# A graph layer on eight cores: the direct tiles' weighing moved ahead of the tile loop, and the columns loaded in four transfers

## The chip, the cores and the metric

The kernel runs on the 8 cores of one Trainium2 chip, the same program on each with other data. The metric is the device time of the slowest core in microseconds. Three runs of the kernel before gave 159.57, 160.41 and 160.51 us; the median is 160.41.

## The reference

A graph convolution over N = 4096 nodes with 256 features, f32. The adjacency is sparse (33,143 ones), and its rows have to be summed whole.

```python
h = relu(layernorm(x))                      # no scale or shift
A = adj + eye(N);  deg = A.sum(axis=1)
dinv = where(deg > 0, rsqrt(deg), 0)
A = A * dinv[:, None] * dinv[None, :]
R = h[:2048] @ weightr;  D = h[2048:] @ weightd
out = x + leaky_relu(A @ concat([R, D]) + bias, 0.01)
```

## The kernel before, in words

Each core owns 512 nodes (4 tiles of 128) and needs the other 3584 as 28 tiles. It loads its own 512 columns of all 32 tiles (`adjT`, 8 MB). A node matters to the core only where its part of `adjT` is not zero; only such nodes' rows of x and adj (17 KB each) are gathered, since their degrees need the whole row.

**SP** issues the plain loads in this order: own x, x of the held tiles, own columns (1 MB), seven chunks of four tiles' columns (1 MB each), weights, bias.

**DVE** finds for each chunk which nodes are needed (`find_needed`, a 2.28 us reduce and three small ones), and later takes each gathered tile (`take_tile`: statistics, its part of the row sum, rectify), turns sums into scales for pairs of tiles, and computes the own tiles' scales at tile 6.

**POOL** issues one gather per tile into a ring of six slots (`slots`). The first waits for chunk 4's landing. The gather of tile t waits until ACT (`act_summed`) and DVE (`dve_taken`) are through with tile t - 6. Tiles 4, 12, 20 and 24 are steered: the rows go to the DMA engines that have least to do, from a list that DVE makes (`list_rows`) out of PE's `steer`.

**ACT** sums 2176 of the 4096 columns of each row (`sum_tile`), takes roots, and scales the rectified rows of a pair of tiles two tiles later (`scale_pair`).

**PE** first adds up all columns of `adjT` (`column_sums`, 64 matmuls of 512 columns), then adds each tile into `z_ps` (`add_tile`, four matmuls, after ACT's scaling), the own tiles too (`add_own`), and at `turn_degree` turns a steered tile's sums back to its nodes' order, for which DVE waits (`read_degree`). The four last tiles, 24 to 27, are direct: their rows are transposed (`turn_direct`), weighed with the weights (`weigh_direct`) while there is time, and added at the end. Each weighing is a handshake with ACT: `copy_turned(n)` copies the transposed block out of PSUM for PE's weighing, and `copy_weighed(n)` the weighed block for DVE and for the next weighing. In the kernel before, PE does them after tiles 4, 6, 8, 10 and 12, and ACT copies at tiles 10, 12, 14, ... (there as `t - TURN_AFTER - 6`).

Everything stands in an order written out by hand: each engine executes its list in sequence and waits on semaphores.

The first half of the sum (tiles 0 to 13) is read from PSUM at `take_z(0)` on DVE, and PE weighs it in `weigh_first`. The end is the sums of tile 26 and of tile 27 (in three parts), scaling, the last four products, and the output.

Of the kernel before, what the change touches and what calls it, by code (L numbers as in the profile page):

```python
# [39 lines left out]
MASKS_FIRST = 6  # L40
NORM_DIRECT_AFTER = 4
OWN_COLUMNS_AFTER = 1
OPEN_AT = 4
# [13 lines left out]
OWN_ADDS_AFTER = (4, 6, 16, 18)  # L57
TURN_AFTER = 4
TAKE_FIRST_AT = 16
# [13 lines left out]
PE_STEER_AFTER = (1, 3, 6)  # L73
TURN_STEERED_BEFORE = (2, 10, 20)
# [6 lines left out]
def build_program():  # L81
# [15 lines left out]
    with ExitStack() as ctx:  # L97
# [74 lines left out]
        own_columns_in = sem("own_columns_in")  # L172
        columns_in = [sem(f"columns_in{k}") for k in range(OTHER_CHUNKS)]
# [8 lines left out]
        fetch_ready = sem("fetch_ready")  # L182
        lanes_ready = sem("lanes_ready")
# [53 lines left out]

        def row_of(t):
            return direct[:, HELD.index(t), :] if t in MIDS else g[:, t % BUFS, :]
# [6 lines left out]
        turned_block = deg_ps[:, 0:C]  # L246
        weighed_block = list_ps[:, 0:C]
# [19 lines left out]
        def _(pool):  # L267
# [26 lines left out]
            pool.wait_ge(columns_in[OPEN_AT], 16)  # L294
            for t in range(OTHERS):
                pool.wait_ge(fetch_ready, t + 1)
# [25 lines left out]
        def _(act):  # L322
# [42 lines left out]
            for t in range(DIRECT[0]):  # L365
# [44 lines left out]
        def _(dve):  # L410
# [10 lines left out]
            def find_needed(k):  # L421
                s = slice(k * CHUNK, (k + 1) * CHUNK)
                dve.wait_ge(columns_in[k], 16)
# [3 lines left out]
                nc.vector.tensor_scalar(fetch[:, s], picked[:, s], float(NONE), None,  # L427
                                        ALU.add).then_inc(fetch_ready, CHUNK)
# [180 lines left out]
            def add_self_loops():  # L609
                dve.wait_ge(own_columns_in, 16)  # L610
# [62 lines left out]
            for k in range(MASKS_FIRST):  # L673
# [10 lines left out]
            for t in range(DIRECT[0]):  # L684
                take_tile(t)
                if MASKS_FIRST + t < OTHER_CHUNKS:
                    find_needed(MASKS_FIRST + t)
# [34 lines left out]
            invert_direct(DIRECT[2])  # L722
            sum_last(0)
            scale_direct(2)
# [18 lines left out]
        def _(pe):  # L743
# [6 lines left out]
            def add_tile(t):  # L750
                pe.wait_ge(g_ready, t + 1)
                half = t // HALF
                first, last = t % HALF == 0, t in (HALF - 1, DIRECT[0] - 1)
# [51 lines left out]
            def add_own(o):  # L805
                pe.wait_ge(own_ready, o + 1)
                for k in range(KC):
                    pe.matmul(z_ps[:, o // OWN_HALF, k, :], g_own[:, o, k * P:(k + 1) * P], adjT[:, OTHERS + o, :],  # L808
                              start=False, stop=False)
# [49 lines left out]
            for k in range(OTHER_CHUNKS):  # L859
                pe.wait_ge(columns_in[k], 16)  # L860
                ins = column_sums(k * CHUNK, (k + 1) * CHUNK, k == 0, k == OTHER_CHUNKS - 1)
                if k == OWN_COLUMNS_AFTER:
# [93 lines left out]
```

## Time and profile before

| what | us |
|---|---|
| median of three runs | 160.41 |
| the profiled execution itself | 158.31 |
| its longest core spans (cores 3 and 5) | 156.2 |
| its other core spans | 153.2 to 155.6 |
| PE, DVE, ACT, POOL busy on core 5 | 118.0, 115.2, 87.2, 47.3 |

The span runs from the first to the last instruction of a core. The 16 DMA engines carry 46 MB into a core: 10.4 MB of plain loads and some 34 to 35 MB of gathered rows. All rows below are of core 5 unless they name another core; L numbers are lines of the kernel before.

### The profile page before, as it was taken

Reading aid. Unit: us, or ns where it says so; the run is one execution under the profiler, and the core shown is the slowest. Engines: PE = TensorE matmul, PEld = TensorE weight load, DVE = VectorE, ACT = ScalarE, POOL = GpSimd, SP = SyncE. Lnnn points to the kernel's source line nnn. Section 1 sums busy time; section 2 is a strip of 40 time slices with the busy share of each in tenths; the row PEclk is TensorE's granted clock in tenths of the full one; section 3 lists DMA queues with packets and bytes.
Section 4 is the critical chain, followed back from the end, with each engine's and each line's share of the span. In section 5 each row is a group of like instructions: output and inputs, shape, how many; then the busy total and the mean of one; then the engine's idle time right before and its main releaser. Section 6 shows DMA issues by size and latency. Waiting matters only on the chain.

```text
span 156.2 us, 1452 instructions; the slowest of 8 cores (153.2 to 156.2 us)
## 1 busy us (share of the span) xinstructions
PE 118.0 (76%) x344; PEld 53.9 (34%) x344; DVE 115.2 (74%) x415; ACT 87.2 (56%) x120; POOL 47.3 (30%) x51
## 2 busy tenths in 40 slices
PE   1000699999996619972999999599999949699850
PEld 1000112312112513521456556244654513458630
DVE  2459788599997999499999648448987086398863
ACT  4997000000373699664997993932968067757330
POOL 7996000374022244402276422012142700000000
PEclk9999999999999755899699999999999996999999
DMA  4999999999999999999999999999999999961003
GB/s 131 244 294 306 344 342 342 336 340 323 334 348 339 348 330 348 328 335 336 338 272 323 321 334 352 318 370 344 315 348 347 336 332 348 326 249 47 2 0 134
DMA packets 6138, 46.09 MB, mean 295 GB/s; under 512 B 2228, under 2 KB 2229, under 8 KB 3054
## 3 DMA queue, kind: packets, MB, share of 16 engines
q0 software_dynamic: 4256, 35.13, 66.6%
q1 hardware_dynamic: 1874, 10.88, 21.8%
q8 instruction: 2, 0.03, 0.1%
q14 instruction: 6, 0.05, 0.1%
HBM read 71.83 MB, written 0.52 MB: 463 GB/s over the span
## 4 chain that ended last, share of the span: by engine, by line
PE 43%; DMA 22%; DVE 16%; ACT 12%; issue 3%; SPq 1%; POOL 0%; DVEq 0%; POOLq 0%
PE z_ps L755 21%; DMA slots<-table,fetch 13%; DMA adjT<-columns 9%; PE deg_ps L746 8%; ACT slots L331 8%; PE z_ps L808 5%; DVE slots L484 3%; ACT g L352 2%; PE list_ps L843 2%; PE z_ps L812 1%; PE y_ps L812 1%; DVE own_rows L737 1%; ACT direct L352 1%; DVE own_rows L740 1%; PE deg_ps L833 1%
## 5 line engine op out<-in xcount | busy, mean ns | idle before, releaser
L331 ACT ACTIVATE slots<-slots 128x2176 f32<-128x2176 f32 (+3 forms) x30 | 56.4, 1881 | 33.4 <-DMA slots<-table,fetch 33.4
L755 PE MATMUL z_ps<-adjT,g 128*128 128x512 f32 x84 | 42.3, 644 | 4.6 <-ACT g L352 4.6
L308 POOL DMA_INDIRECT slots<-table,fetch x21 | 24.5, 1168 | 64.8 <-DVE spread L494 24.8
L746 PE MATMUL deg_ps<-adjT,ones 128*1 128x512 f32 x64 | 30.7, 639 | 12.7 <-DMA adjT<-columns 12.7
L484 DVE SCALAR_TENSOR_TENSOR slots<-slots 128x960 f32<-128x960 f32 (+3 forms) x26 | 27.9, 1072 | 0.1
L755 PEld LDWEIGHTS z_ps<-adjT,g 128*128 128x128 f32 x84 | 16.7, 208 | 23.4 <-issue 17.4
L746 PEld LDWEIGHTS deg_ps<-adjT,ones 128*1 128x1 f32 x64 | 5.4, 88 | 35.6 <-issue 22.5
L424 DVE TENSOR_REDUCE most<-adjT 128x4 f32<-128x2048 f32 x7 | 15.9, 2278 | 1.2 <-DMA adjT<-columns 1.2
L344 ACT ACTIVATE root<-inverse 128x2 f32<-128x2 f32 (+1 forms) x16 | 3.1, 197 | 17.6 <-DVE inverse L520 12.0
L755 PE MATMUL z_ps<-adjT,direct 128*128 128x512 f32 x12 | 8.1, 812 | 6.2 <-ACT direct L352 6.2
L326 ACT ACTIVATE slots<-ones 128x4352 f32<-128x4352 f32 x3 | 11.3, 3813 | 0.0
L292 POOL MEMSET slots<- 128x4352 f32 x3 | 11.0, 3717 | 0.0
L352 ACT ACTIVATE g<-g,c 128x256 f32<-128x256 f32 x21 | 9.6, 497 | 2.5 <-DVE c L540 2.5
L509 DVE BATCH_NORM_STATS2 stats<-slots 128x6 f32<-128x256 f32 x21 | 8.8, 420 | 1.0 <-DMA slots<-table,fetch 1.0
L490 DVE TENSOR_SCALAR g<-slots,meanvar 128x256 f32<-128x256 f32 x21 | 7.4, 353 | 0.7
L808 PE MATMUL z_ps<-adjT,own_rows 128*128 128x512 f32 x16 | 7.8, 613 | 0.0
L312 POOL DMA_INDIRECT slots<-adj_rows,fetch_listed x4 | 4.5, 1126 | 6.1 <-ACT slots L331 3.7
L660 DVE TENSOR_TENSOR z_sb<-z_ps,dinv_row 128x512 f32<-128x512 f32 x4 | 2.6, 683 | 4.5 <-PE z_ps L755 4.5
L852 PE MATMUL y_ps<-direct,adjT 128*128 128x256 f32 x16 | 4.3, 393 | 2.0 <-DVE direct L593 2.0
L755 PEld LDWEIGHTS z_ps<-adjT,direct 128*128 128x128 f32 x12 | 2.5, 222 | 9.4 <-ACT direct L352 7.1
L331 ACT ACTIVATION_READ_ACCUMULATOR slots<-slots 128x1 f32 x30 | 5.7, 189 | 0.0
L843 PE MATMUL list_ps<-w_sb,relu_turned 128*128 128x256 f32 x16 | 4.2, 384 | 1.9 <-ACT relu_turned L359 1.9
(134 smaller groups left out, 148.9 us busy)
## 6 DMA issues: line engine op xcount, KB each, us to landing
adjT<-columns SPq DMA_DIRECT2D x7, 1024.0 KB, 20.7
adjT<-own_columns SPq DMA_DIRECT2D x1, 1024.0 KB, 11.4
direct<-x_direct SPq DMA_DIRECT2D x1, 896.0 KB, 8.2
xs<-x_own SPq DMA_DIRECT2D x1, 512.0 KB, 4.9
w_sb<-weights SPq DMA_DIRECT2D x1, 512.0 KB
out<-own_rows SPq DMA_DIRECT2D x2, 256.0 KB, 2.1
slots<-table,fetch POOLq DMA_INDIRECT x21, 15.7
slots<-adj_rows,fetch_listed POOLq DMA_INDIRECT x4, 17.4
```

The source lines that it names most:

```text
L292: nc.gpsimd.memset(slots[:, s, :], 0.0).then_inc(slot_cleared[s], 1)
L308: nc.gpsimd.indirect_dma_start(out=slots[:, t % RING, :], out_offset=None, in_=table[:, :], in_offset=at, bounds_check=len(TABLE_TILES) * ...
L326: nc.scalar.activation(slots[:, s, :], ones[:, 0:1].broadcast_to([P, ROW]), ACT.Copy, scale=0.0).then_inc(slot_cleared[s], 1)
L331: nc.scalar.activation(cols, cols, ACT.Copy, accum_out=sum_act[:, at:at + 1]).then_inc(act_summed, 1)
L352: nc.scalar.activation(row_of(t), row_of(t), ACT.Copy, scale=c[:, t:t + 1]).then_inc(g_ready, 1)
L424: step(nc.vector.tensor_reduce(most[:, s], adjT[:, s, :], AX_X, ALU.max, apply_absolute_value=True))
L484: return mark(nc.vector.scalar_tensor_tensor(out=left, in0=left, scalar=0.0, in1=right, op0=ALU.add, op1=ALU.add, accum_out=sum_dve[:, at: ...
L490: return nc.vector.tensor_scalar(g[:, t % BUFS, :], x_rows(t), meanvar[:, t, 0:1], 0.0, ALU.subtract, ALU.max)
L509: read = mark(nc.vector.bn_stats(stats[:, t, :], x_rows(t)))
L746: ins = pe.matmul(colsum_ps, ones[:, 0:1], adjT[:, t, :], start=(first and t == t0), stop=(last and t == t1 - 1))
L755: ins = pe.matmul(z_ps[:, half, k, :], row_of(t)[:, k * P:(k + 1) * P], adjT[:, t, :], start=first, stop=last)
L808: pe.matmul(z_ps[:, o // OWN_HALF, k, :], g_own[:, o, k * P:(k + 1) * P], adjT[:, OTHERS + o, :], start=False, stop=False)
```

## The change

Three things, each a table or a line of the hand-written order:

1. The columns are loaded in four transfers of eight tiles (2 MB each): tiles 24 to 27 with the own ones first, then 0 to 7, 8 to 15, 16 to 23. `OPEN_AT = 2` waits for the third. Masks and column sums follow that order, so all seven masks stand ahead of tile 0; before, the last stood behind tile 0.
2. The turning and weighing of the direct tiles stands before and between tiles 0 to 3 on PE, in another PSUM tile, and ACT copies after tiles 2 to 6. The own tiles are added after tiles 3, 3, 7 and 9.
3. A steered tile's degree is turned before tiles 0, 8, 19 and 23 (was 2, 10, 20 and 23); `take_z(0)` stands at tile 17 (was 16); `scale_direct(2)` stands ahead of `sum_last(0)`.

```diff
-MASKS_FIRST = 6
+WIDE = 2 * CHUNK
+WIDE_FROM = (OTHER_CHUNKS - 1) * CHUNK, 0, WIDE, 2 * WIDE
+CHUNK_ORDER = (OTHER_CHUNKS - 1,) + tuple(range(OTHER_CHUNKS - 1))
-OPEN_AT = 4
+OPEN_AT = 2
-OWN_ADDS_AFTER = (4, 6, 16, 18)
-TURN_AFTER = 4
-TAKE_FIRST_AT = 16
+OWN_ADDS_AFTER = (3, 3, 7, 9)
+COPY_TURNED_FROM = 2
+TAKE_FIRST_AT = 17
-TURN_STEERED_BEFORE = (2, 10, 20)
+TURN_STEERED_BEFORE = (0, 8, 19, 23)
...
-        turned_block = deg_ps[:, 0:C]
-        weighed_block = list_ps[:, 0:C]
+        turned_block = z_ps[:, 1, 0, 0:C]
+        weighed_block = z_ps[:, 1, 1, 0:C]
...
-            sp.dma_start(adjT[:, OTHERS:, :], own_columns).then_inc(own_columns_in, 16)
-            for k in range(OTHER_CHUNKS):
-                sp.dma_start(adjT[:, k * CHUNK:(k + 1) * CHUNK, :], other_columns[k]).then_inc(columns_in[k], 16)
+            for w, t in enumerate(WIDE_FROM):
+                sp.dma_start(adjT[:, t:t + WIDE, :], wide_columns[w]).then_inc(wide_in[w], 16)
...
(ACT, in the loop over t, after the sum of tile t and the scaling of a pair)
-                n, odd = divmod(t - TURN_AFTER - 6, 2)
-                if not odd and 0 <= n - 1 < len(DIRECT):
+                n = t - COPY_TURNED_FROM
+                if 0 <= n - 1 < len(DIRECT):
                     copy_weighed(n - 1)
-                if not odd and 0 <= n < len(DIRECT):
+                if 0 <= n < len(DIRECT):
                     copy_turned(n)
...
(PE)
+            turn_direct(0)
             turn_own_degrees()
             steer(3)
+            for n in range(2):
+                weigh_direct(n)
+                turn_direct(n + 1)

             for t in range(DIRECT[0]):
                 if t in TURN_STEERED_BEFORE:
                     turn_degree(TURN_STEERED_BEFORE.index(t))
-                if t == DIRECT[0] - 1:
-                    turn_degree(3)
                 add_tile(t)
+                if t == 1:
+                    weigh_direct(2)
+                    turn_direct(3)
                 if t == SPREAD_AFTER:
+                    weigh_direct(3)
                     spread_dinv()
```

PE of the kernel before, from the last steering matmul to tile 4 (L755 adds a tile's two halves, L787 to L791 turn a degree, L833 turns and L843 weighs a direct tile, L808 adds an own tile):

```order
L778 MATMUL y_ps<-before,need 128x128
L755 MATMUL z_ps<-adjT,g 128x512 x4
L787 MATMUL y_ps<-ones,onehot 128x1
L789 MATMUL y_ps<-sum_act,onehot 128x1
L791 MATMUL y_ps<-sum_dve,onehot 128x1
L755 MATMUL z_ps<-adjT,g 128x512 x4
L802 MATMUL list_ps<-z_sb,ones 128x512
L755 MATMUL z_ps<-adjT,direct 128x512 x2
L808 MATMUL z_ps<-adjT,own_rows 128x512 x2
L833 MATMUL deg_ps<-ident,direct 128x128 x2
```

The same stretch of PE in the changed kernel (L785 steers, L852 weighs, L842 turns, L794 to L798 turn a degree, L762 adds a tile):

```order
L785 MATMUL y_ps<-before,need 128x128
L852 MATMUL z_ps<-w_sb,relu_turned 128x256 x2
L842 MATMUL z_ps<-ident,direct 128x128 x2
L852 MATMUL z_ps<-w_sb,relu_turned 128x256 x2
L842 MATMUL z_ps<-ident,direct 128x128 x2
L794 MATMUL y_ps<-ones,onehot 128x1
L796 MATMUL y_ps<-sum_act,onehot 128x1
L798 MATMUL y_ps<-sum_dve,onehot 128x1
L762 MATMUL z_ps<-adjT,g 128x512 x4
L852 MATMUL z_ps<-w_sb,relu_turned 128x256 x2
L842 MATMUL z_ps<-ident,direct 128x128 x2
L762 MATMUL z_ps<-adjT,g 128x512 x4
```

Behind the last row stand the fourth weighing, the spreading of the own scales and two own tiles. The first degree stands ahead of tile 0 now, and three weighings stand ahead of tile 2.

ACT of the changed kernel from the sum of tile 3 to the sum of tile 7 (L336 sums, L349 takes roots, L357 scales, L368 copies a weighed block, L364 a turned one; before, no copy stood here):

```order
L336 ACTIVATE slots,sum_act<-slots 128x2176
L349 ACTIVATE root<-inverse 128x2
L368 COPY direct<-z_ps 128x256
L364 COPY relu_turned<-z_ps 128x256
L336 ACTIVATE slots,sum_act<-slots 128x2176
L357 ACTIVATE g<-g,c 128x256 x2
L368 COPY direct<-z_ps 128x256
L364 COPY relu_turned<-z_ps 128x256
L336 ACTIVATE slots,sum_act<-slots 128x2176
```

```order
L368 COPY direct<-z_ps 128x256
L364 COPY relu_turned<-z_ps 128x256
L336 ACTIVATE slots,sum_act<-slots 128x2176
L357 ACTIVATE g<-g,c 128x256 x2
L368 COPY direct<-z_ps 128x256
L336 ACTIVATE slots,sum_act<-slots 128x2176
```

Each copy now stands between the sums of two tiles.

## Rows read from the trace of the kernel before

**Rows 1.** the page, parts 2 and 3: DMA engines in 40 slices; the plain loads' queue.

```profile
DMA  4999999999999999999999999999999999961003
...
q1 hardware_dynamic: 1874, 10.88, 21.8%
```

**Rows 2.** stretches of core 5: PE, PEld, DVE, ACT, POOL busy, granted clock, DMA share, GB/s.

```profile
0.00:70.00 70.00, 47.15 (x126) 15.76 (x126) 55.64 (x187) 33.62 (x32) 27.73 (x34) 0.90 0.97 319
70.00:74.00 4.00, 0.89 (x2) 0.57 (x3) 3.76 (x20) 1.45 (x3) 0.99 (x1) 0.96 0.89 280
74.00:78.00 4.00, 4.00 (x7) 1.54 (x6) 3.71 (x18) 4.00 (x7) 0.99 (x1) 0.61 0.72 247
78.00:82.00 4.00, 4.00 (x14) 2.08 (x13) 3.78 (x15) 3.84 (x8) 2.87 (x2) 1.00 0.95 307
86.00:126.00 40.00, 36.86 (x115) 19.30 (x113) 24.56 (x90) 24.59 (x39) 12.25 (x12) 1.00 1.00 339
```

**Rows 3.** line 312 on core 6: issue of tile 26's gather, and its time to landing.

```profile
L312 POOL DMA_INDIRECT slots<-adj_rows,fetch x1: 988/988/988, 118.2 to 118.2; - x1
...
DMA to landing us min/median/max: 21.4/21.4/21.4
```

**Rows 4.** timeline of core 5: start us, length us, instruction, count [idle before, what ended it].

```profile
103.88 1.29 DVE L660 TENSOR_TENSOR z_sb<-z_ps,dinv_row 128x512 f32<-128x512 f32 x2 [4.55 <-PE z_ps L755]
...
124.92 0.22 DVE L477 TENSOR_SCALAR degree<-deg_ps,inv_number 128x1 f32<-128x1 f32 x1 [4.24 <-PE deg_ps L791]
...
141.54 2.00 ACT L331 ACTIVATE slots<-slots 128x2176 f32<-128x2176 f32 x1
```

**Rows 5.** timeline of core 5, POOL: the gather of tile 13.

```profile
71.60 0.99 POOL L308 DMA_INDIRECT slots<-table,fetch  x1 [7.00 <-DVE spread L494]
```

**Rows 6.** timeline of core 5, ACT: the early tiles, and a copy.

```profile
55.16 0.19 ACT L344 ACTIVATE root<-inverse 128x2 f32<-128x2 f32 x1
...
57.25 0.89 ACT L352 ACTIVATE g<-g,c 128x256 f32<-128x256 f32 x2
...
63.03 2.00 ACT L331 ACTIVATE slots<-slots 128x2176 f32<-128x2176 f32 x1
...
72.55 0.51 ACT L352 ACTIVATE direct<-direct,c 128x256 f32<-128x256 f32 x1 [4.54 <-DVE c L540]
...
90.88 0.37 ACT L359 COPY relu_turned<-deg_ps 128x256 f32<-128x256 f32 x1
```

**Rows 7.** timeline of core 5, PE: last steering matmul, additions, one weighing, one turning.

```profile
54.62 0.27 PE L778 MATMUL y_ps<-before,need 128*128 128x128 bf16 x1
...
57.79 4.63 PE L755 MATMUL z_ps<-adjT,g 128*128 128x512 f32 x5 [2.90 <-ACT g L352]
...
64.72 3.68 PE L755 MATMUL z_ps<-adjT,g 128*128 128x512 f32 x8
...
83.95 1.03 PE L843 MATMUL list_ps<-w_sb,relu_turned 128*128 128x256 f32 x4
...
84.81 0.61 PE L833 MATMUL deg_ps<-ident,direct 128*128 128x128 f32 x4
```

**Rows 8.** two PE pauses of core 5, and the stretches around them as in Rows 2.

```profile
96.00:102.00 6.00, 4.05 (x13) 1.95 (x12) 2.77 (x12) 5.38 (x10) 1.78 (x2) 1.00 0.99 334
...
126.00:132.00 6.00, 4.85 (x8) 2.02 (x8) 4.71 (x18) 4.91 (x6) 0.00 (x0) 0.72 0.96 333
...
100.96 1.10 PE L843 MATMUL list_ps<-w_sb,relu_turned 128*128 128x256 f32 x4 [1.95 <-ACT relu_turned L359]
...
127.15 2.67 PE L755 MATMUL z_ps<-adjT,direct 128*128 128x512 f32 x4 [2.34 <-ACT direct L352]
```

**Rows 9.** the page, part 6: the output transfers: count, KB each, us to landing.

```profile
out<-own_rows SPq DMA_DIRECT2D x2, 256.0 KB, 2.1
```

**Rows 10.** timeline of core 5: the first column sum, and tile 2 on DVE.

```profile
15.69 12.14 PE L746 MATMUL deg_ps<-adjT,ones 128*1 128x512 f32 x24 [11.55 <-DMA adjT<-columns]
...
49.09 0.43 DVE L509 BATCH_NORM_STATS2 stats<-slots 128x6 f32<-128x256 f32 x1 [1.77 <-DMA slots<-table,fetch]
```

More of the change, by code:

```diff
@@ L292, in _ @@
                 nc.gpsimd.memset(slots[:, s, :], 0.0).then_inc(slot_cleared[s], 1)
-            pool.wait_ge(columns_in[OPEN_AT], 16)
+            pool.wait_ge(wide_in[OPEN_AT], 16)
             for t in range(OTHERS):
-                pool.wait_ge(fetch_ready, t + 1)
+                if t < DIRECT[0]:
+                    pool.wait_ge(fetch_ready, t + 1)
+                else:
+                    pool.wait_ge(fetch_direct_ready, 1)
                 if t < RING:
@@ L426, in find_needed @@
                                                     op0=ALU.is_gt, op1=ALU.mult))
-                nc.vector.tensor_scalar(fetch[:, s], picked[:, s], float(NONE), None,
-                                        ALU.add).then_inc(fetch_ready, CHUNK)
+                ins = nc.vector.tensor_scalar(fetch[:, s], picked[:, s], float(NONE), None, ALU.add)
+                if k < OTHER_CHUNKS - 1:
+                    ins.then_inc(fetch_ready, CHUNK)
+                else:
+                    ins.then_inc(fetch_direct_ready, 1)
                 mark(nc.vector.tensor_scalar(need[:, s], most[:, s], 0.0, None, ALU.is_gt))
@@ L672, in _ @@
             add_self_loops()
-            for k in range(MASKS_FIRST):
+            find_needed(OTHER_CHUNKS - 1)
+            for k in range(OTHER_CHUNKS - 1):
                 find_needed(k)
@@ L722, in _ @@
             invert_direct(DIRECT[2])
+            scale_direct(2)
             sum_last(0)
-            scale_direct(2)
             add_direct_sums(LAST)
@@ L752, in add_tile @@
                 half = t // HALF
-                first, last = t % HALF == 0, t in (HALF - 1, DIRECT[0] - 1)
+                first, last = t == 0, t in (HALF - 1, DIRECT[0] - 1)
                 for k in range(KC):
@@ L806, in add_own @@
                 pe.wait_ge(own_ready, o + 1)
+                if o == OWN_HALF:
+                    pe.wait_ge(weighed_copied, len(DIRECT))
                 for k in range(KC):
                     pe.matmul(z_ps[:, o // OWN_HALF, k, :], g_own[:, o, k * P:(k + 1) * P], adjT[:, OTHERS + o, :],
-                              start=False, stop=False)
+                              start=(o == OWN_HALF), stop=False)
             def weigh_block(half, b, k):
@@ L858, in _ @@
             spread_engines()
[L859 to L862, printed above, removed]
+            for k in CHUNK_ORDER:
+                pe.wait_ge(chunk_in(k), 16)
+                ins = column_sums(k * CHUNK, (k + 1) * CHUNK, k == CHUNK_ORDER[0], k == CHUNK_ORDER[-1])
+                if k == CHUNK_ORDER[0]:
                     pe.wait_ge(loops_added, OWN_TILES)
@@ L873, in _ @@
                     turn_degree(TURN_STEERED_BEFORE.index(t))
[L874 to L875 removed]
                 add_tile(t)
+                if t == 1:
+                    weigh_direct(2)
+                    turn_direct(3)
                 if t == SPREAD_AFTER:
+                    weigh_direct(3)
                     spread_dinv()
[L879 to L885 removed]
+                for o in range(OWN_TILES):
+                    if t == OWN_ADDS_AFTER[o]:
+                        add_own(o)
                 if t == WEIGH_FIRST_AFTER:
@@ L947 @@
             in_map[f"last{n}"] = np.ascontiguousarray(adj[last, a:b])
-        for k in range(OTHER_CHUNKS):
-            in_map[f"columns{k}"] = np.ascontiguousarray(adjT[:, k * CHUNK:(k + 1) * CHUNK])
+        for w, t in enumerate(WIDE_FROM):
+            in_map[f"columns{w}"] = np.ascontiguousarray(adjT[:, t:t + WIDE])
         in_maps.append(in_map)
```

30 lines of the change are left out of this document (10 added, 20 removed).

## The prediction

> **What bounds the kernel now.** I read the DMA engines' slices first [rows 1]: 9 from the second slice to the 35th, so transfers set the pace until about 140 us of the 156.2, with one dip near 74. The stretches show its depth [rows 2]: share 0.89 in 70 to 74 and 0.72 in 74 to 78, against 1.00 in 86 to 126. After the last landings only a tail of sums, scaling and output is left. Then I asked what a transfer waits for. POOL issued tile 13's gather at 71.60 after 7.00 idle [rows 5], until DVE was through with tile 7; ACT was done with that tile at 65.1 (63.03 and 2.0) [rows 6]. So in the dip a slot's release is what transfers wait for, and whoever holds slots there sets the DMA's end. The late timeline [rows 4] shows what else may be had: DVE stood 4.55 us for PE's tiles before reading the first half, and 4.24 us for a turned degree, so at the end the work runs behind the data. Core 6 has the latest of tile 26's landings: 118.2 and 21.4 make 139.6 [rows 3]. From the start of that tile's sum on ACT (141.54 on core 5) to the end of the span are 14.7 us [rows 4]. A core 6 that sums tile 26 as it lands would end at 139.6 and 14.7, which is 154.3, 1.9 us under the longest span. That is all the late edits can give while the DMA's end stays.
>
> **The columns.** The third transfer completes the same 24 tiles as chunk 4 did, so POOL opens at the same bytes, and packets of 8 KB or 16 KB keep the same total. PE starts its sums at 15.69 [rows 10], when 2 MB of columns are in; that is when the first transfer of now is in, and behind it PE is busy with 64 matmuls that begin with a slow few and then follow each other. DVE loses about 2.5 us waiting for the second transfer, and has one more mask ahead of tile 0 (2.3 us and three small instructions, about 2.75). It had 1.77 idle before tile 2 at 49.09 [rows 10], and the mask that stood behind tile 0 is gone from there. With these it is back in step at tile 2, give or take 0.5. Tiles 6 and 7 are gathered some us later, under transfers of tiles 2 to 5. I cost this edit at nothing, bounds -0.5 and +1; its cover is the full queue up to 60 us.
>
> **The weighing, and what is queued behind it.** This is where I part from the diff's idea. Both sides of the handshake are in order, and ACT's copies now stand ahead of its sums, on which the slots hang. I follow core 5.
> - Before, ACT went from the root at 55.16 straight to tile 4's sum at 55.25 [rows 6]. Now the first weighing must be done. PE steers until 54.89; four weighing matmuls take 0.86 at full clock (1.03 less the last one's drain) and a turning 0.45 [rows 7]. In this stretch the clock is low, so twice that: 56.6 and 57.5. A copy takes 0.37 [rows 6], a little less behind another; tile 4's sum starts at 57.8, 2.5 late.
> - Tile 4 is summed at 59.8, the pair scaled at 60.6 (0.89 with overlap [rows 6]), two copies, tile 5's sum from 61.1 to 63.1, roots 0.2.
> - The third weighing stands behind tiles 0 and 1. PE turns the first degree at 59.8 to 60.4, adds both (8 matmuls, 3.44 at full pace, by 3.68 with drain [rows 7]) until 63.85, weighs until 64.7, turns until 65.15. ACT waits 1.5, copies, and starts tile 6 at 65.5, where before it started tile 7 at 63.03.
> - Tile 6 is summed at 67.5 and the next pair scaled. The fourth copy waits for the fourth weighing, which stands behind tiles 2 and 3, which wait for just this scaling. PE starts at 67.95; 3.44 and 0.86 give 72.25. ACT stands still for 3.9 us, sums tile 7 from 72.5 and ends at 74.5, against 65.1.
> - PE pauses 2.8 us before tile 2. A pause of 2.34 was followed by a granted clock of 0.72 over 126 to 132, one of 1.95 by 1.00 over 96 to 102 [rows 8]; those levels are 1.2 and 2.4 GHz. At 2.8 the drop is the likelier; the low clock took PE's 8 matmuls to 0.86 each instead of 0.43 [rows 7], about 1.7 us more over the stretch it holds, and tile 7's sum ends at 76.2. [...]
>
> ACT had 4.54 us of slack before 72.55 [rows 6], which pays for its own lateness but not for the slots. POOL follows a release by 0.84 (70.76 to 71.60) [rows 5], so tile 13's gather is issued at 75.4, or 77.1 with the low clock, instead of 71.60. Tile 12's waits for tile 6's sum at 67.5 and goes at 68.3.
>
> **What that does to the DMA.** Counting the nodes with an edge to core 5's own in the reference's adjacency gives 690 rows or 12.0 MB for tiles 0 to 11, 1.1 MB for tile 12 and 0.9 for 13. The core had moved 319 GB/s x 70 us = 22.3 MB by 70; less 10.4 of plain loads (10.88 less the output's 0.52 [rows 1]) that is 12.0 MB gathered: nothing but tile 12 was left, which is why the dip begins there. By 78 it was 14.1 [rows 2]. Now tile 12 starts near 70 and is in at about 74 (13.1 MB), and the queue is empty until tile 13's rows start. The trace doesn't show that start; it lies between 1.0 after the issue (the instruction itself, 0.99 [rows 5]) and, as the nearest upper row, 2.1, a whole output transfer [rows 9]. I take 1.5: 76.9, or 78.6. By 78 that makes 13.4 MB, 0.7 short, 2.1 us at 339 GB/s [rows 2]; in the low-clock case 14.3 - 13.1 = 1.2 MB at 78.6, 3.6 us. Later gathers start thinner too (tile 14's at 78.0 or 79.7); I add 0.3. By the Trainium skill (DMA: Bandwidth & Descriptors, on the anatomy of a DMA) the fixed cost of one is about 2.0 us, completion included; if all of it came first, both would be 0.5 more. Nothing gives this back: behind the dip the engines ran at 1.00 already.
>
> **The late edits.** Tiles 0 to 13 are on PE's list with four weighings less behind tile 4 and two own tiles more, and DVE reads the first half a tile later, so the 4.55 goes. The third degree is turned before tile 19, behind 2 own tiles and a tile less (5.2 us), so the 4.24 goes to under 0.5. Then tile 26's landing is what the tail waits for. `scale_direct(2)` ahead of the last sums moves 1 us of DVE work, which was done before the final degree either way: 0 to +0.2.
>
> **Sum.** Core 6 ends at 154.3 + 2.4 = 156.7 with the clock kept, 154.3 + 3.9 = 158.2 with the low clock; core 5 is half a us behind it, so the slowest of eight likely has the low clock. Against 156.2 that is +2.0. The profiled execution took 158.31, 2.1 more than its span, so 160.3 on its scale; the runs' median is 160.41, again 2.1 higher, and a change adds there alike: **162.4**.
>
> **Rivals.**
> - *The clock is kept* on the slow cores: 160.41 + 0.5 = 160.9. The short first pause for it, the 2.8 us against.
> - *Faster: the dip does not deepen.* The first degree now stands ahead of tile 0, so DVE loses its stop there, and had ACT released tile 7 by 71 the queue would never be drier than before. Then only the late gain is left, up to 1.9: 158.5. It decides at tile 7's sum: before 71.2 this rival is right. For it, DVE alone held that slot in the trace; against it, the order of the fourth weighing, which needs PE to run tiles 2 and 3 before 69.
> - *Deeper:* if the low clock also covers tiles 0 and 1 (another 3.4 us on ACT's third wait), tile 13 goes at 80.5, and the queue is empty until 82: some 7 us of DMA. 154.3 + 7 = 161.3, so 165.5. PE's tiles 0 and 1 ran so [rows 7], but behind a pause of 2.90 that is filled now.
> - *The gap is moved, the tail isn't shortened:* PE falls behind again between tiles 14 and 20, and the stops come back there: adds up to 1 to any case.
>
> **How the numbers follow.** What can be told from no change is about 1%, 1.6 us: 158.8 to 162.0. Low clock 0.40 (mostly 161.4 to 163.5), clock kept 0.24, deeper 0.13, faster 0.18, the last 0.05. Slower by over 1%: 0.31 of the first, the deeper one, and 0.03 of the rest: 0.47. Faster by over 1%: 0.17, most of that rival. Within: 0.36. Range: from the faster rival, 158.4, to just under the deeper one's value, 165.0; the likeliest case's own is 161.2 to 163.6.
>
> **What the next profile would show.** Right if ACT's sum of tile 7 starts after 71, with waits of ACT on the weighing's PE line of over 5 us together, the gather of tile 13 goes after 74, and the DMA share falls under 0.6 somewhere in 72 to 79; if DVE's two late stops are under 1 us each; and if tile 26's sum starts within 0.5 us of its landing. Wrong if gather 13 goes before 73, or if the share holds 0.7 though it goes late (then more was queued than I counted), or if the transfers end at 143 as now and the tail is still over 15 us behind tile 26.

## The result, and the profile after

The changed kernel takes **168.5 us** (median of four runs, 167.9 to 170.4) against 160.1 us beside it: a ratio of 1.055, with a 95% interval of 1.045 to 1.064. It is slower, as forecast, by four times as much: the forecast was +2.0 us, the measurement is +8.4, and the range ended at 165.0. In the profiled execution the cores' spans are 159.2 to 167.4 us (before: 153.2 to 156.2). Some executions are disturbed on one die and longer: the medians here count them, the ratios leave them out. The kernel before took 160.0 to 161.1 us from series to series, so runs of different series are compared by their ratios to it, and 1% is 1.6 us.

The page of the changed kernel, slowest core (core 1), in 40 slices: TensorE's granted clock, the DMA engines' share and what they moved. For the kernel before, [rows 1] have the DMA; its clock stands first here.

```profile
PEclk9999999999999755899699999999999996999999
```

```profile
PEclk9999999999996599789999999995555999659999
DMA  4999999999999999861899999999999999830003
GB/s 129 282 293 309 325 305 345 326 341 337 320 339 339 333 325 320 307 242 45 262 291 287 308 320 320 359 334 343 343 340 343 347 323 341 304 156 0 2 0 125
```

The dip near 75 us is now nearly a stop: 45 GB/s in one slice. And the clock's row has something that before had not: four slices of 5, from 113 to 130 us. Both show on core 5, in stretches (columns: length, busy us and instructions of PE, PE's weight loads, DVE, ACT, POOL; then granted clock, DMA share, GB/s):

```profile
0.00:70.00 70.00, 47.97 (x147) 18.91 (x148) 53.34 (x185) 31.72 (x34) 28.51 (x34) 0.94 0.95 312
70.00:74.00 4.00, 4.00 (x9) 1.92 (x8) 3.25 (x15) 0.00 (x0) 0.00 (x0) 0.74 0.72 280
74.00:78.00 4.00, 4.00 (x12) 2.03 (x11) 0.79 (x5) 3.36 (x5) 0.10 (x1) 1.00 0.29 123
78.00:82.00 4.00, 3.33 (x9) 1.31 (x8) 3.78 (x15) 4.00 (x8) 1.87 (x2) 1.00 0.46 124
110.00:127.00 17.00, 15.37 (x28) 8.24 (x29) 12.14 (x36) 10.13 (x13) 5.71 (x7) 0.51 1.00 345
```

Where [rows 2] have 247 and 307 GB/s from 74 to 82, there are 123 and 124. ACT on core 5 shows why (start, duration, line, operation, idle before it and what ended it; L368 copies a weighed block, L336 sums a tile):

```profile
56.74 0.37 ACT L368 COPY direct<-z_ps 128x256 f32<-128x256 f32 x1 [1.87 <-PE z_ps L852]
57.86 2.02 ACT L336 ACTIVATE slots<-slots 128x2176 f32<-128x2176 f32 x1
61.18 2.03 ACT L336 ACTIVATE slots<-slots 128x2176 f32<-128x2176 f32 x1
65.07 0.37 ACT L368 COPY direct<-z_ps 128x256 f32<-128x256 f32 x1 [1.58 <-PE z_ps L852]
65.78 2.02 ACT L336 ACTIVATE slots<-slots 128x2176 f32<-128x2176 f32 x1
74.64 0.37 ACT L368 COPY direct<-z_ps 128x256 f32<-128x256 f32 x1 [5.95 <-PE z_ps L852]
74.91 2.02 ACT L336 ACTIVATE slots<-slots 128x2176 f32<-128x2176 f32 x1
```

The sums of tiles 4 to 7 start at 57.9, 61.2, 65.8 and 74.9. The last is held by the fourth copy, and that by PE, whose tiles 2 and 3 wait for ACT's scaling and then run at the low clock. On core 4 the same pause of 2.86 us was followed by the high clock (second row), and its eight matmuls took 3.70 us instead of 5.40:

```profile
68.34 5.40 PE L762 MATMUL z_ps<-adjT,g 128*128 128x512 f32 x8 [2.86 <-ACT g L357]
67.45 3.70 PE L762 MATMUL z_ps<-adjT,g 128*128 128x512 f32 x8 [2.86 <-ACT g L357]
73.58 1.03 PE L852 MATMUL z_ps<-w_sb,relu_turned 128*128 128x256 f32 x4
```

The third row is core 5's fourth weighing. POOL issues tile 13's gather behind the sum of tile 7, 6.3 us later than before [rows 5]:

```profile
77.89 0.99 POOL L313 DMA_INDIRECT slots<-table,fetch  x1 [8.07 <-ACT slots L336]
```

Two groups of the page tell the rest: DVE's waits for turned degrees, and ACT's waits for the weighing.

```profile
L485 DVE TENSOR_SCALAR degree<-deg_ps,inv_number 128x1 f32<-128x1 f32 x2 | 0.4, 218 | 11.9 <-PE deg_ps L798 11.9
L368 ACT COPY direct<-z_ps 128x256 f32<-128x256 f32 x4 | 1.5, 368 | 10.2 <-PE z_ps L852 10.2
```

The 11.9 us on DVE are the stops for the third degree, 8.22, and the fourth, 3.72. The change was to end the third, 4.24 us before [rows 4]; the fourth was 2.56. Core 1, the slowest, has the third behind this stretch of PE (L828 and L821 are `weigh_first`, L762 adds tiles, L798 turns the third degree):

```profile
103.82 4.03 PE L762 MATMUL z_ps<-adjT,g 128*128 128x512 f32 x9
114.13 1.19 PE L828 MATMUL y_ps<-bias_sb,ones 1*128 1x256 f32 x2 [6.29 <-DVE z_sb L668]
115.25 2.07 PE L821 MATMUL y_ps<-w_sb,z_sb 128*128 128x256 f32 x4
126.58 7.14 PE L762 MATMUL z_ps<-adjT,g 128*128 128x512 f32 x12
133.91 0.36 PE L798 MATMUL deg_ps<-sum_dve,onehot 128*128 128x1 f32 x2
```

On DVE of the same core the wait for tile 17's data, the read of the first half, and the stop; then ACT, which stands 9.25 us for the same degree, and its sum of tile 26:

```profile
109.07 0.43 DVE L517 BATCH_NORM_STATS2 stats<-slots 128x6 f32<-128x256 f32 x1 [2.89 <-DMA slots<-table,fetch]
112.70 1.29 DVE L668 TENSOR_TENSOR z_sb<-z_ps,dinv_row 128x512 f32<-128x512 f32 x2
134.39 0.22 DVE L485 TENSOR_SCALAR degree<-deg_ps,inv_number 128x1 f32<-128x1 f32 x1 [8.22 <-PE deg_ps L798]
135.23 0.20 ACT L349 ACTIVATE root<-inverse 128x2 f32<-128x2 f32 x1 [9.25 <-DVE inverse L528]
152.23 2.00 ACT L336 ACTIVATE slots<-slots 128x2176 f32<-128x2176 f32 x1
```

PE is through with tile 15 at 107.8 and stands 6.29 us, since DVE reads the first half only behind tile 17's place. Then the clock is low from 113.2 to 130.2, and `weigh_first` takes 12.5 us (114.13 to 126.58) against about 6.7 before. The third degree comes 8.22 us late, and from there ACT's sums run behind the data: tile 26 had landed at 145.9 and is summed from 152.23 on.

### The profile page after: what moved, and what is told of

Its sections match the earlier page's. It is cut to its first block, busy times and chain, and to the rows that moved or that the text cites. A ratio compares the mean times of both kernels' runs of the same rounds, so it can differ in the third digit from the quotient of the medians.

```text
span 167.4 us, 1448 instructions; the slowest of 8 cores (159.2 to 167.4 us)
## 1 busy us (share of the span) xinstructions
PE 126.8 (76%) x344; PEld 59.4 (35%) x344; DVE 115.5 (69%) x415; ACT 87.6 (52%) x120; POOL 47.9 (29%) x51
## 4 chain that ended last, share of the span: by engine, by line
DMA 38%; PE 25%; DVE 13%; ACT 13%; issue 7%; SPq 1%; POOL 1%; POOLq 0%; DVEq 0%
DMA slots<-table,fetch 22%; DMA adjT<-columns 16%; PE z_ps L762 11%; ACT slots L336 10%; PE z_ps L821 2%; PE y_ps L821 2%; PE z_ps L852 2%; DVE slots L492 2%; PE y_ps L828 1%; PE z_ps L828 1%; PE deg_ps L803 1%; ACT root L349 1%; DVE own_rows L744 1%; POOL slots L313 1%; DVE z_sb L668 1%
## 5 line engine op out<-in xcount | busy, mean ns | idle before, releaser
L336 ACT ACTIVATE slots<-slots 128x2176 f32<-128x2176 f32 (+3 forms) x30 | 56.5, 1882 | 38.1 <-DMA slots<-table,fetch 38.1
L762 PE MATMUL z_ps<-adjT,g 128*128 128x512 f32 x84 | 45.0, 683 | 7.4 <-ACT g L357 7.4
L313 POOL DMA_INDIRECT slots<-table,fetch x21 | 25.2, 1201 | 64.3 <-ACT slots L336 22.5
L753 PE MATMUL deg_ps<-adjT,ones 128*1 128x512 f32 x64 | 30.2, 631 | 12.3 <-DMA adjT<-columns 12.3
L762 PEld LDWEIGHTS z_ps<-adjT,g 128*128 128x128 f32 x84 | 17.5, 216 | 28.7 <-issue 19.3
L349 ACT ACTIVATE root<-inverse 128x2 f32<-128x2 f32 (+1 forms) x16 | 3.2, 197 | 18.8 <-DVE inverse L528 11.7
L357 ACT ACTIVATE g<-g,c 128x256 f32<-128x256 f32 x21 | 9.6, 497 | 2.5 <-DVE c L548 2.5
L485 DVE TENSOR_SCALAR degree<-deg_ps,inv_number 128x1 f32<-128x1 f32 x2 | 0.4, 218 | 11.9 <-PE deg_ps L798 11.9
L545 DVE TENSOR_TENSOR square<-root 128x2 f32<-128x2 f32 x12 | 1.9, 158 | 9.4 <-ACT root L349 9.4
L762 PE MATMUL z_ps<-adjT,direct 128*128 128x512 f32 x12 | 6.0, 618 | 2.2 <-ACT direct L357 2.2
L828 PE MATMUL y_ps<-bias_sb,ones 1*128 1x256 f32 x4 | 2.4, 701 | 6.3 <-DVE z_sb L668 6.3
L317 POOL DMA_INDIRECT slots<-adj_rows,fetch_listed x4 | 3.9, 987 | 10.7 <-DVE spread L502 5.9
L368 ACT COPY direct<-z_ps 128x256 f32<-128x256 f32 x4 | 1.5, 368 | 10.2 <-PE z_ps L852 10.2
L821 PE MATMUL z_ps<-w_sb,z_sb 128*128 128x256 f32 x16 | 6.2, 527 | 0.0
```

The costliest lines, as they stand in the source:

```text
L313: nc.gpsimd.indirect_dma_start(out=slots[:, t % RING, :], out_offset=None, in_=table[:, :], in_offset=at, bounds_check=len(TABLE_TILES) * ...
L336: nc.scalar.activation(cols, cols, ACT.Copy, accum_out=sum_act[:, at:at + 1]).then_inc(act_summed, 1)
L357: nc.scalar.activation(row_of(t), row_of(t), ACT.Copy, scale=c[:, t:t + 1]).then_inc(g_ready, 1)
L753: ins = pe.matmul(colsum_ps, ones[:, 0:1], adjT[:, t, :], start=(first and t == t0), stop=(last and t == t1 - 1))
L762: ins = pe.matmul(z_ps[:, half, k, :], row_of(t)[:, k * P:(k + 1) * P], adjT[:, t, :], start=first, stop=last)
L821: return pe.matmul(y_block(b), z_sb[:, k, b * P:(b + 1) * P], w_sb[:, half, k, :], start=False, stop=False)
```

## The experiments

**Two theories.** *The handshake*: ACT's copies stand ahead of its sums and wait for PE's weighings, slots come free late, and the DMA queue runs empty near 75 us (this is the prediction's mechanism). *The pause*: PE, freed of work, reaches `weigh_first` before the half is read, stands still for 2.7 to 6.3 us, loses its clock, and the third degree and the tail slip behind the data. *Rivals*: the wider column transfers; the low clock by itself, whatever set it off.

What each run's profile shows is collected here, so that the cases can be read side by side: means over the eight cores of one profiled execution, from the records of each core (tile 26's landing and the lag over the cores that have the record, six to eight). "Lag" is the start of tile 26's sum less its landing; "pause" is PE's wait ahead of `weigh_first`, mean and longest; "low" is the time between 90 and 150 us at the low clock. The row wide_only shows how far two executions can lie apart where the times of the kernels agree: 1.6 us in the gather, 1.7 in the landing, 3.9 in the slowest core. Smaller differences between single rows say nothing.

| kernel | gather 13 issued | tile 26 landed | lag | pause | third degree's stop | low | slowest core |
|---|---|---|---|---|---|---|---|
| before | 70.4 | 137.7 | 2.6 | 0 | 4.2 | 3.4 | 156.2 |
| wide_only | 72.0 | 139.4 | 3.5 | 0 | 4.2 | 5.1 | 160.1 |
| after | 77.9 | 144.5 | 3.6 | 4.0 (6.3) | 5.2 | 18.7 | 167.4 |
| take16 | 78.4 | 145.6 | 0.9 | 0 | 0.1 | 12.8 | 163.5 |
| busy5 | 78.5 | 145.5 | 1.8 | 0.2 (1.0) | 0 | 8.9 | 165.8 |
| relaxed | 70.6 | 138.6 | 3.8 | 3.7 (5.7) | 5.4 | 19.9 | 160.4 |
| fourth_later | 73.5 | 140.9 | 3.5 | 2.5 (4.0) | 4.0 | 19.6 | 161.9 |
| relaxed_take16 | 71.0 | 139.9 | 0.3 | 0 | 0.1 | 11.5 | 156.8 |
| relaxed_busy5 | 70.7 | 139.3 | 1.4 | 0.2 (1.8) | 1.3 | 9.0 | 159.4 |
| early_degrees_2 | 68.9 | 135.8 | 0.9 | 0 | 2.1 | 2.3 | 153.7 |

### The columns alone: wide_only

The kernel before with the four transfers, the mask and sum order that goes with them, and nothing else.

> The kernel before with the column edit alone: four transfers of eight tiles, their masks ahead of tile 0 and the column sums in that order; weighing, degrees, own tiles, read of the first half and final order as before. Theory: costs nothing within 1 us either way (0.994 to 1.006). Rival (the wide transfers or the masks ahead of tile 0 are what slows the change): 1 to 4% slower, with gathers or tile 2 late.

Measured: 161.26 us against 161.08, ratio 1.002 (0.998 to 1.006). The columns cost nothing and give nothing that these runs can tell.

### The half read one tile earlier: take16

```diff
-TAKE_FIRST_AT = 17
+TAKE_FIRST_AT = 16
```

> The changed kernel with the first half read from PSUM after tile 16 again, nothing else. Theory clock: the pause of 4.1 to 6.3 us ahead of the first weighing (its line 828) goes, since the read stands a tile earlier; the granted clock stays high from 98 to 120, the first weighing takes about 6.8 us instead of 12.6, the third degree comes 6 to 9 us earlier, and tile 26's sum starts within 1 us of its landing instead of 4.4 to 6.3 behind it. Span 4 to 6 us below the changed kernel's 167.4, so 161.5 to 163.5, still 3 to 4% above the kernel before, since the empty stretch of the DMA queue at 74 to 80 is not touched. Rival (the order itself, not the clock): the same gain, but with the low clock still there. Rival (the whole loss is the DMA's): no gain, within 1 us.

Measured: 165.53 us, ratio 1.026 (1.015 to 1.037), so 2.9 points of the 5.5% go, some 4.6 us. PE of core 1:

```profile
103.91 0.69 PE L828 MATMUL y_ps<-bias_sb,ones 1*128 1x256 f32 x2
104.53 1.13 PE L821 MATMUL y_ps<-w_sb,z_sb 128*128 128x256 f32 x4
110.56 3.60 PE L762 MATMUL z_ps<-adjT,g 128*128 128x512 f32 x8
117.58 3.55 PE L762 MATMUL z_ps<-adjT,g 128*128 128x512 f32 x4 [3.42 <-ACT g L357]
```

No pause, `weigh_first` in 6.65 us, the third degree in time. PE now stands at 117.58 instead, ahead of tile 18, whose scaling it waits for; the third degree is in time all the same, and the tail starts close behind the landing (lag 0.9). What is left is the late landing.

### The clock kept through the pause: busy5

```diff
+KEEP_BUSY = 5
...
                 pe.wait_ge(consts_in, 32)
+                for _ in range(KEEP_BUSY):
+                    pe.matmul(deg_ps[:], ident[:], adjT[:, OTHERS, :], start=True, stop=True)
                 pe.wait_ge(z_ready[0], KC)
```

Five products of 512 columns whose result nobody reads fill PE's pause; the half is still read at 17.

> The changed kernel with five idle products of 128x512 (about 4.3 us, into a part of PSUM that nothing reads) in the pause ahead of the first weighing, on PE alone; the read of the first half stays after tile 17. Theory clock: PE has no pause over 2 us there, the clock stays high, the first weighing takes 6.8 us, and the span falls by 3 to 6 us to 161.5 to 164.5. Rival (the place of the read is what costs): the weighing starts as late as now, and with a high clock little changes: under 1.5 us. Rival (it was the DMA alone): no change.

Measured: 168.52 us, ratio 1.050 (1.039 to 1.060), 0.5 points under the changed kernel's with intervals that overlap, where 161.5 to 164.5 was expected. PE of core 1:

```profile
107.90 4.45 PE L828 MATMUL deg_ps<-adjT,ident 128*128 128x512 f32 x10
113.37 0.69 PE L831 MATMUL y_ps<-bias_sb,ones 1*128 1x256 f32 x2 [1.02 <-DVE z_sb L669]
113.99 1.13 PE L822 MATMUL y_ps<-w_sb,z_sb 128*128 128x256 f32 x4
137.86 3.78 PE L763 MATMUL z_ps<-adjT,g 128*128 128x512 f32 x4 [5.87 <-ACT g L358]
```

The edit did what it should: the clock stays at 1.00 over 110 to 127, and the third degree's stop is gone on every core. The time did not follow. PE pauses 5.87 us at 137.86 instead and the low clock comes at 130 to 150, ahead of the fourth degree; the mean lag is down from 3.6 to 1.8, yet the slowest core (core 3) still sums it 4.4 behind its landing. Core 3 was the slowest in all four executions, with spans of 165.0 to 167.4, 1.1 to 3.5 above the next core. The mean span of the eight cores, over the executions that the ratios count, is 163.9 for the changed kernel, 162.5 here and 161.9 for take16: the mean core gained 1.4 of take16's 2.0 us, and one core kept that from the metric. Why core 3, is not known. So with the handshake in place the kept clock did not show in the time.

### The handshake relaxed: relaxed

```diff
-                n = t - COPY_TURNED_FROM
-                if 0 <= n - 1 < len(DIRECT):
+                n, odd = divmod(t - COPY_TURNED_FROM, 2)
+                if not odd and 0 <= n - 1 < len(DIRECT):
                     copy_weighed(n - 1)
-                if 0 <= n < len(DIRECT):
+                if not odd and 0 <= n < len(DIRECT):
                     copy_turned(n)
...
```

ACT copies after tiles 2, 4, 6, 8 and 10; PE (its lines are left out here) weighs before tile 0 and after tiles 1, 3 and 5, so that each weighing should be ready when ACT comes to it.

> The changed kernel with the handshake loosened: ACT copies after tiles 2, 4, 6, 8 and 10 and not 2 to 6, and PE weighs ahead of tile 0 and after tiles 1, 3 and 5, so that each copy finds its weighing done. Theory handshake: ACT has no wait over 1 us for a weighing, its sum of tile 7 starts near 63 as in the kernel before instead of 75, the gather of tile 13 goes at 70 to 72 instead of 78, the empty stretch at 74 to 80 is a dip as before or less, and tile 26 lands at 139 to 140 instead of 145 to 146. The late stretch is then fuller and its clock may stay or fall: 157 to 162 of span. Rival (the wide transfers empty the queue): the gather of tile 13 goes early and the DMA's share still falls under 0.5 at 72 to 80.

Measured: 163.25 us, ratio 1.014 (1.004 to 1.024): 4.1 points less than the changed kernel, some 6.5 us. Core 1's stretches at the old dip and at the late stretch, and its PE (pause, then `weigh_first` to 119.86):

```profile
74.00:78.00 4.00, 2.49 (x8) 1.14 (x6) 3.66 (x14) 4.00 (x7) 1.21 (x2) 1.00 0.95 319
110.00:127.00 17.00, 17.00 (x40) 8.83 (x39) 8.17 (x27) 7.22 (x9) 5.94 (x6) 0.66 0.99 340
...
107.42 1.19 PE L828 MATMUL y_ps<-bias_sb,ones 1*128 1x256 f32 x2 [5.28 <-DVE z_sb L668]
108.53 2.08 PE L821 MATMUL y_ps<-w_sb,z_sb 128*128 128x256 f32 x4
119.86 5.32 PE L762 MATMUL z_ps<-adjT,g 128*128 128x512 f32 x10
```

The dip is gone (0.95 against 0.25 on core 1 and 0.29 on core 5), gather 13 goes at 70.6 on the mean and tile 26 lands 5.9 us earlier than in the changed kernel. The pause is all there, with its low clock and a lag of 3.8: it needs neither the dip nor ACT's early waits.

### One copy moved: fourth_later

```diff
-                if 0 <= n - 1 < len(DIRECT):
+                if 0 <= n - 1 < len(DIRECT) - 1:
                     copy_weighed(n - 1)
...
+                if t == 8:
+                    copy_weighed(3)
```

> The changed kernel with one edit: ACT copies the fourth weighed block after tile 8 instead of after tile 6. Theory (the fourth copy is the largest stop, 5.95 us on core 1): tile 7's sum starts 5 to 6 us earlier, near 69, the gather of tile 13 goes at 72 to 73 instead of 78, now held by DVE or by that sum; the last landing falls by 3 to 5 us to 145 to 147, and the late clock loss stays. Span 163 to 166 against 167.4, runs 1.5 to 3% below the changed kernel's 168.5. Rival (the DMA's end does not hang on that gather): the landing of tile 26 stays at 144 to 146.

Measured: 164.01 us, ratio 1.022 (1.011 to 1.033). Moving the one copy that waits for tiles 2 and 3 gives 3.3 of the handshake's 4.1 points. Gather 13 still goes at 73.5 instead of 70.6, which leaves something for the three earlier copies; the 0.8 points between the two kernels are within their intervals.

### Both undone: relaxed_take16 and relaxed_busy5

The relaxed kernel with the half read at 16, and the relaxed kernel with the five idle products.

> The loosened handshake and the read of the first half after tile 16 together. In the loosened kernel alone the DMA ended as in the kernel before (last landings 142 to 145 us), but PE paused 1.1 to 5.7 us ahead of the first weighing, the clock was low from about 105 to 122 and the third degree came 5 to 8 us late. Theory (two independent costs, the handshake and that pause): both are gone, tile 26's sum starts within 1.5 us of its landing, span 154.5 to 157, 0.98 to 1.00 of the kernel before. Rival (PE has too little to do now, so the clock falls somewhere else late): the third degree is in time, but the clock is low for 10 us or more between 118 and 150, and the span stays at 156 to 159.

> The loosened handshake with five idle products of 128x512 ahead of the first weighing (PE alone; the read of the first half still after tile 17). It tells clock from order where the DMA no longer hides either. Theory clock: with the pause filled the clock stays high over 105 to 122, the first weighing takes 6.8 us, the third degree is waited for less than 1.5 us, and the span falls 2 to 4 us below the loosened kernel's 160.4. Rival (the later read costs, not the clock): the weighing starts as late, and the span stays within 1 us of 160.4.

Measured: 158.78 us, ratio 0.989 (0.982 to 0.996), and 159.96, ratio 0.992 (0.986 to 0.997). Here the filler is worth 2.2 points (3.6 us) and the read at 16 is worth 2.5 (4.0 us). In the filler's profile the one core that still paused 1.8 us had a low clock from 111.4 to 121.6, a third-degree stop of 5.6 and the longest span, 159.4; no other core was over 156.7. Low clock, late degree and late end go together there, though this is one core of one execution, which took 161.41 us and is not among those behind the ratio.

The four corners add up within the noise. The handshake costs 6.5 us with the pause there (after against relaxed) and 6.0 without it (take16 against relaxed_take16), the pause 4.6 and 4.0; without both, the rest of the change is 1.8 us faster than before. -1.8, 6.2 and 4.3 make 8.7, and 8.4 were measured. Each of these differences of ratios carries about 2 us either way. Taken from the mean span of the cores and not from the slowest one, the handshake costs 5.4 and 6.8 and the pause 2.0 and 3.4 (163.9 after, 158.5 relaxed, 161.9 take16, 155.1 relaxed_take16): both are there by either measure, and the pause weighs more on the slowest core.

### What of the change is worth having: early_degrees and early_degrees_2

The kernel before, with this alone:

```diff
-TURN_STEERED_BEFORE = (2, 10, 20)
+TURN_STEERED_BEFORE = (0, 8, 19, 23)
...
-                if t == DIRECT[0] - 1:
-                    turn_degree(3)
```

> The kernel before with the degrees of the steered tiles turned ahead of tiles 0, 8, 19 and 23 and nothing else. Theory: DVE's waits of 2.0 and 1.9 us for the first two go, the third comes one tile (1.7 us) earlier, which shortens the wait of 4.2 to about 2.5; the gather of tile 13 goes up to 2 us earlier and the dip is a little less deep. Span 0.5 to 2 us less, 0.988 to 1.000. Rival (turning the first degree ahead of tile 0 makes PE wait for tile 4's sums and starts the additions later): 0 to 1% slower, with PE's first addition later than 57.8.

> The kernel before with the degrees turned before tiles 0, 8, 19 and 23 once more, since its first series (157.74 us, ratio 0.986 with 0.978 to 0.993) and the series with 18 and 22 (159.55, 0.998 with 0.992 to 1.003) lie apart by more than the stop of DVE explains. If the gain is real, the ratio is 0.980 to 0.992 again and tile 26's sum starts within 1.5 us of its landing. If it was the chance of six runs, 0.992 to 1.003, as with 18 and 22.

Measured: 157.74 us, ratio 0.986 (0.978 to 0.993), and in the second series **155.91 us, ratio 0.977** (0.968 to 0.986). It beats both kernels, and by more than the late stops alone. DVE's read of the first degree on core 5 before, then on core 3 now, with its third:

```profile
64.97 0.22 DVE L477 TENSOR_SCALAR degree<-y_ps,inv_number 128x1 f32<-128x1 f32 x1 [2.00 <-PE y_ps L791]
```

```profile
63.19 0.22 DVE L477 TENSOR_SCALAR degree<-y_ps,inv_number 128x1 f32<-128x1 f32 x1
120.76 0.22 DVE L477 TENSOR_SCALAR degree<-deg_ps,inv_number 128x1 f32<-128x1 f32 x1 [2.52 <-PE deg_ps L791]
```

In the second series the first degree's stop is gone, DVE releases tile 7's slot earlier, gather 13 goes at 68.9 and tile 26 lands 1.9 us earlier; the lag falls from 2.6 to 0.9. The two make 3.6 us; the ratio makes 3.7. The first series' ratio makes 2.3, and in its profile the stop is gone too and the lag is 1.1, but gather 13 went at 69.7 and tile 26 landed at 138.0, no earlier than before. The shorter lag shows in both; the earlier landing in one execution only. This is the prediction's faster rival, on a kernel whose ACT is left alone.

### One tile earlier still: early_18_22 and relaxed_18_22

`TURN_STEERED_BEFORE = (0, 8, 18, 22)`, on the kernel before and on relaxed_take16.

> The kernel before with the steered degrees turned before tiles 0, 8, 18 and 22 (weighing, columns, own tiles and the read at 16 as before). In the run with 0, 8, 19 and 23 DVE still stood 0.2 to 2.5 us for the third degree and 2.6 to 4.4 us for the fourth. If these stops hold up the last tiles' sums, turning one tile earlier takes 2 to 3 us off each and 0 to 1.5 us off the time: 156.5 to 157.7 us. If they lie beside the transfers (tile 26's sum then starts at its landing anyway), the time stays within 157.4 to 158.1. If PE now stands for the sums of tiles 20 and 24 instead, it is 158 to 159.

> The changed kernel with the relaxed weighing (copies at every second tile from 2 to 10), the first half read at 16, and the degrees turned before 0, 8, 18 and 22. The same with 19 and 23 took 158.78 us (0.989), against 157.74 of the kernel before with earlier degrees alone. If the fourth degree's stop is what separates them from the landing, 157.3 to 158.3 us here. If the granted clock that falls at 125 to 140 in that kernel (it has less late work on PE) sets the tail, it stays 158.3 to 159.2.

Measured: 159.55 us, ratio 0.998 (0.992 to 1.003), and 160.13, ratio 1.003 (0.997 to 1.009): the gain is gone in both. PE of core 0 in the first:

```profile
128.11 0.28 PE L787 MATMUL deg_ps<-ones,onehot 128*128 128x1 f32 x2
134.53 0.59 PE L789 MATMUL deg_ps<-sum_act,onehot 128*128 128x1 f32 x2 [6.13 <-ACT slots L331]
```

The third degree's stop is 0 on all cores, but PE now stands 6.13 us for tile 24's sum with tile 22 unadded behind it, and the lag is 2.3 again. Where tile 24 was turned before tile 23, core 3 had no wait there. So turning earlier paid until the turned tile's own sum was what PE waited for.

### The read at 17 without the early weighing: early_take17

> The kernel before with steered degrees turned before tiles 0, 8, 19 and 23 and the first half read at tile 17 instead of 16; weighing, columns and own tiles as before. The run with the degrees alone took 157.74 us (0.986). If reading at 17 by itself opens the pause ahead of the first weighing, on PE's side: PE has its weighings after tiles 4 to 12 and two own tiles less behind it than in the changed kernel, so it comes 4 us later to the first weighing; the read is one tile (about 4.5 us) later. I expect a pause of 1 to 3 us there, a granted clock that falls on some cores, and 158 to 160 us. If the pause needs the early weighing, the run takes 157.4 to 158.2 and no core pauses over 1 us there.

Measured: only one of six runs counts, with 158.25 us, so the time bears no verdict. The profile is of one of the other five, and for the order of PE's work it is enough: no core pauses over 0.9 us ahead of `weigh_first`. PE of core 1 shows why:

```profile
100.05 2.04 PE L843 MATMUL list_ps<-w_sb,relu_turned 128*128 128x256 f32 x4 [3.31 <-ACT relu_turned L359]
101.89 7.27 PE L755 MATMUL z_ps<-adjT,g 128*128 128x512 f32 x12
109.09 0.69 PE L819 MATMUL y_ps<-bias_sb,ones 1*128 1x256 f32 x2
```

In the order of before, the last weighing waits for ACT's copy at tile 16 and so keeps tiles 13 to 15 behind it; PE comes to `weigh_first` at 109.09, when the half has been read. PE's idle time stands ahead of that weighing here (3.31 us) and ahead of `weigh_first` in the changed kernel, where the last weighing has left this place. The pause needs both, the read at 17 and what the change moved on PE; the weighing is the part that explains it, but the own tiles moved with it, and no run parts the two.

## Why the prediction was wrong

**The columns** at nothing, within -0.5 and +1: right (1.002).

**The handshake**: right in mechanism and place. The sums of tiles 4 to 7 were replayed at 57.8, 61.1, 65.5 and 74.2 with the low clock, and came at 57.9, 61.2, 65.8 and 74.9; PE's pause of 2.8 was 2.86 and the clock fell behind it, from 68.6 to 72.0, as on six other cores; core 4 kept it. Gather 13 went at 77.9 against 77.1.

**What that does to the DMA**: undersized. The term was 3.9 us; tile 26 landed 5.6 later on core 5 (144.8 against 139.2) and 6.8 on the mean, and undoing the handshake alone took 6.0 to 6.5 us off the time. Core 5 shows where the rest went (stretches, in the columns of above):

```profile
77.00:80.00 3.00, 2.33 (x6) 0.87 (x5) 2.68 (x11) 3.00 (x7) 0.99 (x1) 1.00 0.02 3
80.00:82.00 2.00, 2.00 (x6) 0.95 (x5) 1.90 (x8) 2.00 (x4) 0.99 (x1) 1.00 0.89 244
```

The queue is empty from 77 on. But for one packet, tile 13's rows start at 80.1 and not at 78.6, since the gather was issued 0.8 us later than forecast and its rows came 2.2 us after the issue, not 1.5; then they come at 244 GB/s, not at once at 339. The stretches add up to 23.9 MB by 82, against 25.7 before [rows 2]: 1.7 MB short, which is 5.0 us at 339 GB/s, where the sum stopped counting at 78.6 with 3.6. The later start is 1.5 us. By 95 it is 2.0 MB, 6.0 us: another 1.0 went on thinner rates behind the stop, for which the sum had added 0.3. That tile 14's and 15's gathers, also behind ACT's late sums, had nothing queued ahead of them fits this, but no run tests it. Half a MB of the shortfall was there at 70 us already (312 GB/s against 319), in relaxed too, where the landing was not late by it.

**The late edits**: this is the step that failed. "The 4.55 goes" and "the 4.24 goes to under 0.5" stood on PE's work having shrunk ahead of the read and of the third degree. The first held: the read came to DVE without a wait. The second did not, since the step counted PE's work and not when PE may start `weigh_first`: that needs DVE's read, which stands behind DVE's part of tile 17, and PE now came to it first. PE stood 2.7 to 6.3 us there, then 10 to 17 us were at the low clock, and the third degree was 1.4 to 8.2 us late, 5.2 on the mean. Tile 26's sum started 3.6 us behind its landing, not at it. That lost 4.0 to 4.6 us, which with the DMA's 2.1 to 2.6 above its term is the whole miss of 6.1 (168.5 against 162.4) to within the runs' spread: what the edits of the degrees won (1.8 us, the 1.9 of the sum) is there, but under it. The rival *the gap is moved, the tail isn't shortened* named this, with a chance of 0.05 and a price of "up to 1"; the mechanism was right, its price a quarter of the measured one.

**The rivals**: the dip not deeper fell with the trace (tile 7's sum at 74.9, not before 71.2). The clock was kept on core 4 alone, where gather 13 went at 75.3, as that rival had it (75.4), and the span, 159.2, is the shortest; a metric of the slowest core does not see it. *Deeper* had the right depth of DMA loss (7 us, measured 6.8 on the mean) for a wrong reason: on core 5 tiles 0 and 1 took 3.68 us for eight matmuls, as before at the high clock [rows 7]. It gave 165.5, and the changed kernel without the pause, take16, came to 1.026 times before, 164.6 on the forecast's scale.

By the prediction's own list: ACT's waits on the weighing over 5 us (10.2 on core 1), gather 13 after 74 and a share under 0.6 came true. Of "DVE's two late stops" one went, ahead of the read, and the other, for the third degree, grew to 7.8 us on core 5. Tile 26's sum within 0.5 us of its landing came out as 3.6. These two lines were the ones to have priced.

**What stays open**: why busy5 gained at most 0.8 us where relaxed_busy5 gained 3.6, that is, why core 3 stayed behind in every execution of it; so how the pause's 4 us divide between the clock and the late read is not settled. Nor is it known why tile 26 lands 0.4 to 1.2 us later in each of the four kernels without the pause than in its partner with it (on the cores where both have the record); by the row wide_only this may be scatter. And why the same pause of 2.86 us cost seven cores the clock and core 4 not (in take16, cores 1 and 5 kept it), no run here tells.

## What to carry to other kernels

Work moved off a busy engine moves its idle time somewhere: before moving it, find the next instruction of that engine that waits for another one, since there the idle time collects, with whatever is queued behind it. A copy that serves another engine must not stand ahead of an instruction that frees a slot of a full DMA queue, unless its producer is certainly done; here that cost 6.0 to 6.5 us. And of a change in several parts, the small one may be the good one: three numbers of a table, alone, gave 1.4% in one series and 2.3% in the other.

## What the hardware did that I had not expected

The low clock outlasted steady work. On core 1 the granted clock was low from 113.2 to 130.2 us though PE was busy almost throughout from 114.13 on. The four windows of 4 us, in the columns of above:

```profile
114.00:118.00 4.00, 3.87 (x8) 2.17 (x8) 3.86 (x10) 2.88 (x3) 0.62 (x1) 0.50 1.02 344
118.00:122.00 4.00, 4.00 (x9) 2.12 (x8) 3.42 (x14) 2.56 (x6) 1.35 (x2) 0.50 1.00 347
122.00:126.00 4.00, 4.00 (x9) 2.34 (x9) 3.24 (x9) 3.97 (x4) 1.24 (x1) 0.50 0.98 338
126.00:130.00 4.00, 4.00 (x7) 1.75 (x7) 0.16 (x1) 0.00 (x0) 2.83 (x4) 0.50 0.99 336
```

What PE ran there were products of 256 columns with a weight load each, a dozen us of them, and the clock came back only 3.6 us after the additions of 512 columns had begun (126.58). On core 5 the earlier loss, from 68.6 to 72.0, fell in additions of 512 columns and lasted 3.4 us; in take16 and busy5 core 1's `weigh_first` began and ended at 1.00. Why the low clock lasted so long behind this pause is not shown. The Trainium skill (TensorE: Matmul & The Clock Gate, Part 1: The HAM clock gate) says that "the default state is throttled, and activity releases the throttle". The measurement differs and decides: an engine that the trace shows as busy for 16 us was not released. For this kernel it means that a pause ahead of `weigh_first` costs some 6 us of PE time (12.5 against 6.65), not the 1.7 us that a pause ahead of tile additions cost (5.40 against 3.68).
